# Second norm's rows transposed by VectorE and a DRAM scratch instead of TensorE; six projection units ahead of the MLP's first layer

**Trace summary.** The page is one execution under the profiler, slowest core; times in us unless marked ns, Lnnn a source line. Parts: engine busy times, 40 slices in busy tenths (PEclk is TensorE's granted clock), DMA queues, the critical chain, the costliest instruction groups (busy, mean ns, idle before and its releaser), DMA issues.

```text
span 659.4 us, 20554 instructions
## 1 busy us (share of the span) xinstructions
PE 647.0 (98%) x8462; PEld 615.7 (93%) x8462; DVE 458.4 (70%) x896; ACT 309.7 (47%) x553; POOL 244.3 (37%) x325
## 2 busy tenths in 40 slices
PE   5999999999999999999999999999999999999997
PEld 5889999999999999999999999999999999999797
DVE  5685957849487593957849486684957759496775
ACT  3575626436363444616435362544626345462542
POOL 1224334333442534334334432533344344433431
PEclk9999999999999999999999999999999999999999
DMA  8544142432414234151433414234241433424101
GB/s 271 167 129 127 50 113 80 143 95 95 111 64 124 83 127 111 67 137 35 143 95 108 101 69 129 71 132 106 95 112 53 126 91 126 97 74 131 50 2 49
DMA packets 98850, 67.46 MB, mean 102 GB/s; under 512 B 55056, under 2 KB 93392, under 8 KB 98832
## 3 DMA queue, kind: packets, MB, share of 16 engines
q1 hardware_dynamic: 98832, 67.21, 34.8%
HBM read 44.25 MB, written 22.94 MB: 102 GB/s over the span
## 4 chain that ended last, share of the span: by engine, by line
PE 94%; DVE 2%; ACT 1%; DMA 1%; POOL 1%; SPq 1%; issue 0%; DVEq 0%; POOLq 0%
PE dense L387 81%; PE scores L387 5%; PE att L387 4%; PE probs_t_ps L387 2%; PE dense L429 2%; DMA qk<-in_L_cond_W_mod_dram 1%; PE probs_t_ps L472 0%; DVE probs L870 0%; ACT probs_t L716 0%; DVE h_lo L937 0%; DVE row_max L865 0%; ACT gelu L708 0%; SPq L318 0%; POOL x L1245 0%; POOL o_buf L1243 0%
## 5 line engine op out<-in xcount | busy, mean ns | idle before, releaser
L387 PE MATMUL dense<-h_hi,wqkv_hi 128*128 128x256 f32 x512 | 148.7, 290 | 0.0
L387 PE MATMUL dense<-h_hi,wqkv_lo 128*128 128x256 f32 x512 | 145.2, 284 | 0.0
L387 PE MATMUL dense<-h_lo,wqkv_hi 128*128 128x256 f32 x512 | 145.2, 284 | 0.0
L673 ACT ACTIVATE qk<-dense 128x512 f32<-128x512 f32 x128 | 75.7, 592 | 122.0 <-PE dense L387 119.0
L387 PEld LDWEIGHTS dense<-h_hi,wqkv_hi 128*128 128x128 f32 x512 | 98.5, 192 | 2.0 <-issue 0.8
L387 PEld LDWEIGHTS dense<-h_lo,wqkv_hi 128*128 128x128 f32 x512 | 98.6, 192 | 0.0
L387 PEld LDWEIGHTS dense<-h_hi,wqkv_lo 128*128 128x128 f32 x512 | 98.4, 192 | 0.0
L1229 POOL TENSOR_TENSOR probs<-probs,row_inv 128x512 f32<-128x512 f32 x64 | 74.9, 1189 | 59.0 <-DVE row_inv L878 59.0
L387 PE MATMUL dense<-w_hi,g_hi 128*128 128x256 f32 x256 | 74.0, 289 | 0.0
L387 PE MATMUL dense<-h_hi,w_hi 128*128 128x256 f32 x256 | 72.8, 284 | 0.3 <-DVE h_lo L937 0.2
L387 PE MATMUL dense<-wout_hi,att_hi 128*128 128x256 f32 x256 | 72.6, 284 | 0.0
(11 more groups left out here) (116 smaller groups left out, 1612.3 us busy)
## 6 DMA issues: line engine op xcount, KB each, us to landing
probs_t<-turned_rows SPq DMA_DIRECT2D x112, 128.0 KB, 2.8
gate<-gate_rows SPq DMA_DIRECT2D x64, 128.0 KB, 3.1
turned_rows<-xn SPq DMA_DIRECT2D x14, 512.0 KB, 2.6
turned_rows<-probs SPq DMA_DIRECT2D x14, 512.0 KB, 2.7
x_ln<-in_x_dram SPq DMA_DIRECT2D x18, 256.0 KB, 3.0
x_res<-in_x_dram SPq DMA_DIRECT2D x16, 256.0 KB, 2.7
features<-x_ln SPq DMA_DIRECT2D x60, 64.0 KB, 1.8
h<-features SPq DMA_DIRECT2D x60, 64.0 KB, 2.5
```

Source lines behind the costliest of these rows:

```text
L387: return nc.tensor.matmul(ps, a, b, start=start, stop=stop)
L673: nc.scalar.activation(dst, src, ACT.Copy).then_inc(made, 1)
```

**Starting point.**

| what | value |
|---|---|
| measured time, median of 3 runs | 661.88 us (661.82 to 661.93) |
| the profiled execution's own time | 661.22 us |
| its span | 659.4 us |
| PE (TensorE matmul) busy | 647.0 us, 98% |
| DVE (VectorE) busy | 458.4 us, 70% |
| ACT (ScalarE) busy | 309.7 us, 47% |
| POOL (GpSimd) busy | 244.3 us, 37% |
| chain that ended last | PE 94%, DVE 2%, ACT 1%, DMA 1%, POOL 1% |
| granted TensorE clock | 9 of 10 or more in all 40 slices |

**Reference program.**

```python
mod = silu(c) @ W_mod + b_mod              # c: (64, 1, 256), W_mod: (256, 1536)
sh_msa, sc_msa, g_msa, sh_mlp, sc_mlp, g_mlp = split(mod, 6)
x = x + g_msa * attention(layernorm(x) * (1 + sc_msa) + sh_msa)   # x: (64, 64, 256)
x = x + g_mlp * (gelu((layernorm(x) * (1 + sc_mlp) + sh_mlp) @ W1 + b1) @ W2 + b2)
# attention: 16 heads of 64, qkv = x @ W_qkv (256 x 3072), softmax(q k^T / 8) v, then @ W_out + b_out
# W1: 256 x 1024, W2: 1024 x 256, all float32
```

**Modification.** In the loop the four transposes on TensorE are gone. VectorE turns each tile of the second norm's rows in blocks of 32 into the `gelu` buffer (`turn_rows2`), the sync engine stores both tiles to a scratch in DRAM and then loads both as features (`sort_features2`), and VectorE scales them in place (`scale2_in_place`), now behind both row sums of tile 0. The gating and addition of tile 1 of the attention's result go from GpSimd to VectorE (`second_sum`), as does the order of what follows: tile 1's statistics now come at the end of a step. TensorE makes six projection units ahead of the first layer instead of four, and none between the two layers. ScalarE and GpSimd have their lists reordered to match. The last step still transposes with TensorE. Some semaphores are merged.

```diff
--- before.py
+++ after.py
@@ -29,15 +29,15 @@
 
 
 
-UNITS = ["v0", "v1", "v2", "v3", "ln2t", "qk0", "qk1", "qk2", "qk3", "ff1_0", "ff1_1", "ff1_2", "ff1_3", "qk4", "qk5",
+UNITS = ["v0", "v1", "v2", "v3", "qk0", "qk1", "qk2", "qk3", "qk4", "qk5", "ff1_0", "ff1_1", "ff1_2", "ff1_3",
          "ff2_0", "ff2_1", "qk6", "o0", "o1", "qk7"]
 BANK = {unit: i % 3 for i, unit in enumerate(UNITS)}
 
 EARLY_BANK = {f"qk{u}": u % 3 for u in range(6)}
 EARLY_BANK.update({"ln1t0": 1, "ln1t1": 0, "qk6": 1, "qk7": 2})
 
-FIRST_BANK = {"v0": 0, "v1": 1, "v2": 2, "v3": 0, "qk0": 1, "qk1": 2, "qk2": 0, "qk3": 1, "qk4": 2, "o0": 0, "qk5": 1,
-              "qk6": 2, "o1": 1, "qk7": 2}
+FIRST_BANK = {"v0": 0, "v1": 1, "v2": 2, "v3": 0, "qk0": 1, "qk1": 2, "qk2": 0, "qk3": 1, "qk4": 0, "o0": 2, "qk5": 0,
+              "qk6": 1, "o1": 0, "qk7": 1}
 
 END_BANK = {"ln2t": 1, "ff1_0": 2, "ff1_1": 0, "ff1_2": 1, "ff1_3": 2, "ff2_0": 0, "ff2_1": 1}
 
...
+        turned2 = [gelu[:, t, 0:DIM].rearrange("p (f q) -> p f q", q=BLOCK) for t in range(TILES)]
+        features2 = [nc.dram_tensor(f"features2_{t}", (DIM // BLOCK, BLOCK, P // BLOCK, BLOCK), F32, kind="Internal").ap() for t in range(TILES)]
...
+            def sort_features2(turned_before, sent):
+
+                for t in range(TILES):
+                    sp.wait_ge(turned2_made, turned_before[t])
+                    for g in range(P // BLOCK):
+                        sp.dma_start(features2[t][:, :, g, :].rearrange("f k q -> k f q"),
+                                     turned2[t][g * BLOCK:(g + 1) * BLOCK, :, :]).then_inc(features2_in, 16)
+                sp.wait_ge(features2_in, sent)
+                for t in range(TILES):
+                    sp.dma_start(h2[:, :, t * P:(t + 1) * P], features2[t].rearrange("(c j) k g q -> (j k) c (g q)", c=DC)).then_inc(h2_in, 16)
+
             def load_res(d, turn):
 
-                hold(sp, x2_made[1], turn.before)
+                for t in range(TILES):
+                    hold(sp, x2_made[t], turn.before)
                 src = x_v[d] if isinstance(d, int) else x_v[bass.ds(d, 1), :, :, :].squeeze(0)
                 sp.dma_start(x_res[:, :, :], src).then_inc(xres_in, 16)
                 load_gate(gate1, 0, d, gate1_in)
@@ -330,7 +346,7 @@
             for i in range(3):
...
 
                 prev, this, nxt = turns(sp, s)
+                if has_next:
+                    sort_features2([sp.snap(s * 2 - 1), sp.snap(s * 2)], sp.snap(s * 128))
                 load_res(s, this)
                 if has_next:
                     turned_before, stores = sp.snap(s * 2 - 2), sp.snap(s * 16)
@@ -543,8 +561,7 @@
...
                     values(u, this)
                 for t in range(TILES):
                     scores(t, this)
-                rows2_transposed(prev)
-                for u in range(4):
+                for u in range(6):
                     project_qk(u, nxt)
                 for u in range(4):
                     ff1(u, prev)
-                project_qk(4, nxt)
-                project_qk(5, nxt)
                 ff2(0, prev)
                 ff2(1, prev)
                 for t in range(TILES):
@@ -627,7 +641,7 @@
             pe.wait_ge(cond_in, 16)
...
                 take_qk(0, nxt)
-                high_part(h2_hi, h2, h2_made, h2_hi_made, prev.made)
                 take_qk(1, nxt)
                 take_qk(2, nxt)
+                high_part(h2_hi, h2, h2_made, h2_hi_made, prev.made)
                 exp(1, 0, this)
                 take_qk(3, nxt)
                 exp(1, 1, this)
-                for u in range(3):
+                take_qk(4, nxt)
+                take_qk(5, nxt)
+                for u in range(4):
                     gelus(u, prev)
-                take_qk(4, nxt)
-                gelus(3, prev)
-                take_qk(5, nxt)
                 for t in range(TILES):
                     for b in range(2):
                         att_high(t, b, this)
@@ -819,7 +832,7 @@
                 for u in range(4):
                     gelus(u, this, END_BANK)
 
-            act.wait_ge(c_t_done, 1)
...
+            def scale2_in_place(d, arrived):
+                dve.wait_ge(h2_in, arrived)
+                hv = h2[:, :, :].rearrange("p c (b k) -> p c b k", b=NB)
+                nc.vector.tensor_tensor(hv, hv, mod_t[:, SC2, :, bass.ds(d * NB, NB)].unsqueeze(3).to_broadcast([P, DC, NB, SEQ]),
+                                        ALU.mult).then_inc(scaled2, 1)
+
+            def turn_rows2(t, this):
+                dve.wait_ge(xn2_made[t], this.made)
+                apart(dve, dve_passed, this.made)
+                nc.vector.transpose(turned2[t], xn2[:, t, :].rearrange("p (f k) -> p f k", k=BLOCK)).then_inc(turned2_made, 1)
+
+            def second_sum(this):
+
+                gated_sum(1, o_buf, o_biased, gate1, o_gated, x_res, x2, x2_made, this)
+
             def turn_rows1(far):
...
                 stores, loads = dve.snap(s * 16), dve.snap(s * 16 + 48)
                 scale1_in_place(dve.snap(s + 1), dve.snap(s * 64))
-                ln2_stats(1, prev)
                 ln2_rows(1, prev)
+                turn_rows2(1, prev)
                 h1_low(0, nxt)
                 h1_low(1, nxt)
                 maxima(0, 0, this)
                 subtract(0, 0, this)
                 maxima(0, 1, this)
                 subtract(0, 1, this)
-                scale2(dve.snap(s - 1), prev)
                 sums(0, 0, this)
                 sums(0, 1, this)
+                scale2_in_place(dve.snap(s - 1), dve.snap(s * 32))
                 maxima(1, 0, this)
                 h2_low(prev)
                 subtract(1, 0, this)
@@ -1072,12 +1103,10 @@
                 turn_probs(0, 1, this)
                 sums(1, 0, this)
                 sums(1, 1, this)
-                split_gelu(0, prev)
                 turn_probs(1, 0, this)
-                split_gelu(1, prev)
                 turn_probs(1, 1, this)
-                split_gelu(2, prev)
-                split_gelu(3, prev)
+                for u in range(4):
+                    split_gelu(u, prev)
                 ln1_stats(far, loads)
...
                 project_biased(0, this)
                 ln2_stats(0, this)
+                project_biased(1, this)
+                dve.wait_ge(y_made[1], prev.made)
+                second_sum(this)
+                ln2_stats(1, this)
                 ln2_rows(0, this)
-                project_biased(1, this)
+                turn_rows2(0, this)
 
             def last_step():
...
                 shift1(pool.snap(s + 1), nxt)
-                ln2_root(1, prev)
+                normalise_probs(0, 0, this)
                 shift2(pool.snap(s - 1), prev)
-                normalise_probs(0, 0, this)
                 normalise_probs(0, 1, this)
                 normalise_probs(1, 0, this)
                 normalise_probs(1, 1, this)
...
                 attention_sum(0, this)
-                ln2_root(0, this)
-                attention_sum(1, this)
+                for t in range(TILES):
+                    ln2_root(t, this)
```

More of the change, by code:

```diff
@@ L197, in dit_block_kernel @@
         filled = sem("filled")
-        c_exp_made, silu_step, c_t_done = sem("c_exp_made"), sem("silu_step"), sem("c_t_done")
-        silu_t_made, mod_ps, mod_made, gates_made = sem("silu_t_made"), sem("mod_ps"), sem("mod_made"), sem("gates_made")
+        c_exp_made, silu_step = sem("c_exp_made"), sem("silu_step")
+        mod_ps, mod_made = sem("mod_ps"), sem("mod_made")
         x_in, xres_in, gate1_in, gate2_in, stored = (sem(n) for n in ("x_in", "xres_in", "gate1_in", "gate2_in", "stored"))
@@ L206, in dit_block_kernel @@
         turned1_made, features_in, h1_in = sem("turned1_made"), sem("features_in"), sem("h1_in")
+        turned2_made, features2_in, h2_in = sem("turned2_made"), sem("features2_in"), sem("h2_in")
         turned_made, written, moved = sem("turned_made"), sems("written", 2), sems("moved", 2)
@@ L331, in _ @@
                 load_small(i)
-            sp.wait_ge(gates_made, 1)
+            sp.wait_ge(mod_made, 5)
             sp.dma_start(gate_rows, gates).then_inc(stored, 16)
@@ L544, in first_step @@
                 project_qk(0, nxt, FIRST_BANK)
-                pe.wait_ge(mod_made, 4)
-                pe.wait_ge(gates_made, 1)
+                pe.wait_ge(mod_made, 5)
                 transpose_probs(0, 0, this)
@@ L629, in _ @@
                 last = nc.tensor.transpose(s_ps[0][:, c * BATCH:(c + 1) * BATCH], c_in[:, c * P:(c + 1) * P], ident[0:BATCH, 0:BATCH])
-            last.then_inc(c_t_done, 1)
+            last.then_inc(mod_ps, 1)
             def modulation(ps, w):
@@ L638, in modulation @@
                 last.then_inc(mod_ps, 1)
-            pe.wait_ge(silu_t_made, 1)
+            pe.wait_ge(silu_step, 3)
             pe.wait_ge(wmod1_in, 16)
@@ L820, in last_step @@
                     gelus(u, this, END_BANK)
-            act.wait_ge(c_t_done, 1)
+            act.wait_ge(mod_ps, 1)
```

(21 more changed lines are left out.)

**Forecast.** The prediction took TensorE as the loop's bound (98% busy). Per step, 1.0 us of new waiting less 0.41 us of transposes gave +0.6 us, over 14 steps about +8.4 us: 670 us, range 656 to 679 us.

**Effect.** Run time went up by 2.8%.

| what | before | changed |
|---|---|---|
| median of 5 runs | 661.92 us (661.82 to 662.13) | 680.51 us (680.06 to 681.27) |
| ratio, 95% interval | | 1.0283 (1.0272 to 1.0294) |
| the profiled execution's own time | 661.22 us | 680.32 us |
| its span | 659.4 us | 678.5 us |
| one loop step, mean of the 13 periods between the first `project_biased(0)` in the loop and the last | 39.33 us | 40.64 us |

A forecast was written before the change was run, and what follows sets the result against it.

The forecast's parts named there:

- TensorE is the bound, and four transposes a step cost 0.41 us: Loop step: TensorE is 98% busy and waits for nothing shown between steps; removing its four transposes saves 5.7 us in all.
- The rows come back from DRAM in time: Second norm's rows, stored and reloaded: expected in SBUF before VectorE asks for them; no size given.
- The scaling starts at 5.47 us, the low part 1.35 us later than before: MLP tail: row sums going first move the h2 scaling by 1.62 us to 347.01, its low part to near 349.5.
- The list behind it has no slack: VectorE, low part to last gelu split's end (348.16 to 360.04): same operations, no slack, so the end moves to about 361.4.
- TensorE waits about 1.0 us, net +0.6 us a step: Second layer's first product: fourth quarter due at 360.43 waits about 1.0 us for the last split; less 0.41 us of transposes.
- 14 steps times the net: Whole loop: +0.6 us a step over 14 steps gives about +8.4 us.
- The loss comes since two projection units no longer stand between the layers and cover the tail: Between MLP layers: two projection units covered the tail before; now first runs straight into second and TensorE waits about 1.0 us.

**Why the prediction had the right side and a size less than half of what was measured.**

Times below are counted from the start of the attention's first score in a loop step. The split of a gelu quarter is its parting into a high and a low part on VectorE, and the fourth quarter is that of the second layer's first product, which reads the last split.

The main cause of the measured outcome: the change moved the scaling of the second norm's features (`h2`) behind two row sums on VectorE, their shift behind a normalisation on GpSimd, and their high part behind two more copies on ScalarE. Their low part so started at 8.37 us instead of 6.62, VectorE's list behind it ended 1.88 us later (20.38 instead of 18.50), and TensorE waited for the last gelu split inside the second layer. With only these three places put back, and the DRAM scratch and the new order of units kept, the kernel took 660.86 us instead of 680.51. With only a delay of that kind (the shift and the high part late) put into the kernel before with the new order, transposes on TensorE and no scratch, it took 678.52 us, against 662.69 us with the new order alone. Each of the two reasons seems to be nearly enough by itself. The shift and the high part in their late places gave a low part at 8.19 us with a scaling as early as before. In the changed kernel the late scaling led: GpSimd idled 0.74 us for it ahead of the shift and ScalarE 0.49 us for the shift. A late scaling alone was not run.

The step that failed in size is TensorE's wait for the last split. It was put at about 1.0 us a step (0.97 by its terms) and was 1.64. Of the difference, 0.12 us came from the start of the scaling, 0.28 from the way from scaling to low part, 0.13 from VectorE's list behind it, and 0.14 from the start of the quarter behind the split's end. The step that failed in its reason is the role of the new order of units, six projection units ahead of the first layer and none between the layers (last point below).

Point by point:

- *TensorE is the bound, and four transposes a step cost 0.41 us.* Right: from first score to first projection the time fell from 2.44 to 2.02 us, 0.42 us a step, 5.9 us in 14 steps. It did not show as a gain, since TensorE then waited for VectorE anyway. Even with the scaling, the shift and the high part put back ahead the gain was only 1.25 us beside the kernel before on the same chip. TensorE still waited for the last split there: the second layer started at 16.51, so with a quarter every 0.72 us the fourth was due at 18.67, but the split ended at 18.88 and the quarter started at 19.02. And VectorE waited for the loads of `h2`, 1.66 us in the first loop step and 6.3 us in all, and that first step took 1.6 us longer than before.
- *The rows come back from DRAM in time.* Right for the changed kernel: its scaling waited 0.3 us for a transfer once in all steps. With the scaling moved forward the loads let it start at 4.24 us in the step looked at, 1.35 us ahead of their use in the changed kernel.
- *The scaling starts at 5.47 us, the low part 1.35 us later than before.* The first was right (5.59), the second was the term that was mis-sized: 1.75 us. The prediction put 2.5 us between scaling and low part, shorter than the 2.77 us it had read, for which no row spoke. It measured 2.78: scaling 0.84, shift 1.04 and high part 0.63 us, with the waits between engines.
- *The list behind it has no slack.* Right for the changed kernel: from the low part's start to the last split's end it is 11.88 us before and 12.01 after. With the new order alone it is 12.51, as VectorE there waits 0.47 us for the last two gelus, so a slightly later low part need not have cost anything there (not run).
- *TensorE waits about 1.0 us, net +0.6 us a step.* The place of the wait was right and the size was off: the fourth quarter started at 19.30 before, was due at 18.88 without the transposes, and started at 20.52, so 1.64 us of waiting and a net of +1.22 us at that place; 13 periods give 1.31 us each. The forecast was a small difference of two larger terms, so that the 0.5 us by which the last split's end was misjudged (forecast 361.4, measured 20.38 behind the score, which is 361.92 on the clock of the trace before) nearly doubled it, and the start of the second layer's read 0.14 us behind it added the rest.
- *14 steps times the net.* Nearly: 13 periods give 17.0 us, but the first loop step grew by 2.2 us (from 36.45 to 38.67 between the results of the first step's and the loop's first `project_biased`), 0.9 us more than the others. The scratch isn't needed for that: the kernel with the delay and without the scratch grew by 2.1 us in the same step.
- *The loss comes since two projection units no longer stand between the layers and cover the tail.* This step failed. The order alone took 662.69 us, and the changed kernel with the two units put back between the layers took 685.83 us, 5.3 us slower than without them: the first layer then is due at 7.9 us and starts at 9.4, when the low part is ready. The new order was not the loss; a late `h2` costs under either order, and the order only chooses where TensorE waits. It did use up the 0.80 us of slack in front of the fourth quarter (0.15 us are left with the order alone).

By the Trainium skill, page "SBUF — State Buffer", section "SBUF: two separate sides", VectorE and GpSimd share a port pair as an exclusive lock, which a VectorE operation with two inputs in SBUF contends for against a GpSimd operation that reads SBUF. The traces agree that such operations hold each other up: the low part of the first gelu split, which reads two buffers, took 1.42 us in the kernel before, where it started at 354.25 inside GpSimd's normalisations (352.89 to 355.12), and 0.69 us in the changed kernel, where it ran after them. That gain of 0.7 us was taken back at once, as VectorE waited 0.48 and 0.29 us for the same normalisations ahead of the two transposes of the probabilities. The two rows of the kernel before come first, then the two of the changed kernel:

```profile
354.25 1.42 DVE L956 TENSOR_TENSOR g_lo<-gelu,g_hi 128x512 fp32r<-128x512 f32 x1
352.89 2.23 POOL L1229 TENSOR_TENSOR probs<-probs,row_inv 128x512 f32<-128x512 f32 x2 [3.12 <-DVE row_inv L878]
...
366.12 0.71 DVE L994 STREAM_TRANSPOSE probs<-probs 128x512 f32<-128x512 f32 x1 [0.48 <-POOL probs L1261]
367.12 0.71 DVE L994 STREAM_TRANSPOSE probs<-probs 128x512 f32<-128x512 f32 x1 [0.29 <-POOL probs L1261]
```

**What to carry to other kernels.**

Where engines work through fixed lists, ask of every operation that is moved back what stands behind it in each list, not only who reads it: here 1.75 us of delay in one low part came out at the end of a VectorE list of 12 us and cost 1.3 us in every step, on a kernel whose TensorE is 97% busy. Look for the place at which the producer's list ends just ahead of its reader (0.80 us of slack before, 0.14 after) and spend nothing there. When a forecast is the difference of a gain and a wait of like size, work the chain out by the measured intervals as they stand, and widen the range by the error of both.

**What the runs showed that was not expected.**

- Small waits that repeat are nearly invisible in the list of waits: of 1.64 us a step that TensorE lost in the changed kernel it books 0.29 us to the splits. The pitch of the quarters shows them: 1.06 us against 0.72, and 1.06 to 1.07 us too in the kernels with the short shift and with the delay without the scratch.
- The chain that ended last is no sure sign of such a loss. Its TensorE share fell from 94% to 58% in the changed kernel (680.51 us), but stayed at 90% in the kernel with the delay and without the scratch (678.52 us), and at 94% in the changed kernel with the shift cut to one column (669.89 us).
- The eight stores of 32 KB landed in 1.6 us each and the two loads of 128 KB in 2.2 us (medians); 3.80 us of the trip is the issuing of the eight stores one after the other. For transfers issued from GpSimd the Trainium skill, page "DMA: Bandwidth & Descriptors", section "Anatomy of one DMA — SWDGE (gpsimd) path", gives a fixed cost of about 2.0 us. All transfers here are issued by the sync engine, so no run shows that figure, and the measured landing decides.
